# Layer 1 of a four-layer graph network: the adjacency is added to the weighted mask by accumulating transfers issued from GpSimd

**Profiler page.** The page is one execution under the profiler, slowest core; times in us unless marked ns, Lnnn a source line. Parts: engine busy times, 40 slices in busy tenths (PEclk is TensorE's granted clock), DMA queues, the critical chain, the costliest instruction groups (busy, mean ns, idle before and its releaser), DMA issues.

```text
span 560.8 us, 10184 instructions
## 1 busy us (share of the span) xinstructions
PE 526.7 (94%) x3346; PEld 470.5 (84%) x3346; DVE 382.4 (68%) x802; ACT 210.9 (38%) x345; POOL 102.7 (18%) x234
## 2 busy tenths in 40 slices
PE   1989999999999999999998999999999999999982
PEld 0569998999888888888886898988888898988881
DVE  3889868777888787888865555666665555566542
ACT  3478543444335434444322333333222233333220
POOL 0332433122111211111120001111111111111112
PEclk9999999999999999999999999999999999999996
DMA  8969865454342424232320222111222222211200
GB/s 349 413 242 393 346 231 216 150 192 181 130 171 76 150 75 150 81 144 93 132 76 0 77 77 84 58 46 75 84 84 84 84 75 84 84 50 49 81 9 22
DMA packets 13271, 72.86 MB, mean 130 GB/s; under 512 B 1856, under 2 KB 4160, under 8 KB 5184
## 3 DMA queue, kind: packets, MB, share of 16 engines
q1 hardware_dynamic: 12240, 68.04, 33.2%
q10 hardware_dynamic: 1008, 4.52, 2.0%
HBM read 70.46 MB, written 2.10 MB: 129 GB/s over the span
## 4 chain that ended last, share of the span: by engine, by line
PE 86%; DVE 7%; issue 2%; ACT 1%; POOL 1%; DMA 1%; ACTq 0%; DVEq 0%; POOLq 0%
PE psum L1107 19%; PE psum L1244 6%; PE psum L1146 5%; PE psum L1148 5%; PE psum L1147 5%; PE psum L1245 5%; PE psum L1246 5%; PE psum L1229 4%; PE psum L1089 3%; PE psum L1091 3%; PE psum L1090 3%; PE psum L1270 3%; PE psum L1193 2%; PE psum L1197 2%; PE psum L1138 2%; PE psum L1044 2%
## 5 line engine op out<-in xcount | busy, mean ns | idle before, releaser
L1107 PE MATMUL psum<-X,incidences 128*128 128x256 f32 x512 | 117.9, 379 | 1.2 <-DVE incidences L724 1.2
L1107 PEld LDWEIGHTS psum<-X,incidences 128*128 128x128 f32 x512 | 95.0, 190 | 13.4 <-issue 1.7
L593 ACT ACTIVATE part_hi<-psum 128x512 fp32r<-128x512 f32 x64 | 36.5, 596 | 160.7 <-PE psum L1229 160.7
L1244 PE MATMUL psum<-opA_hi,part_hi 128*128 128x256 f32 x256 | 77.9, 304 | 3.7 <-DVE part_lo L860 2.6
L1246 PE MATMUL psum<-opA_hi,part_lo 128*128 128x256 f32 x256 | 72.3, 282 | 0.0
L1245 PE MATMUL psum<-opA_lo,part_hi 128*128 128x256 f32 x256 | 72.3, 282 | 0.0
L860 DVE TENSOR_TENSOR part_lo<-psum,part_hi 128x512 fp32r<-128x512 f32 x64 | 42.7, 688 | 28.8 <-ACT part_hi L593 28.8
L1244 PEld LDWEIGHTS psum<-opA_hi,part_hi 128*128 128x128 f32 x256 | 48.7, 190 | 9.4 <-issue 5.9
L1089 PE MATMUL psum<-opA_hi,part_hi 128*128 128x256 f32 x192 | 54.5, 284 | 1.9 <-DVE part_lo L693 1.9
L1146 PE MATMUL psum<-keyT_hi,q_hi 128*128 128x512 f32 x128 | 53.4, 417 | 2.5 <-DVE q_lo L801 1.4
L1090 PE MATMUL psum<-opA_lo,part_hi 128*128 128x256 f32 x192 | 54.3, 283 | 0.0
(11 more groups left out here) (148 smaller groups left out, 1005.8 us busy)
## 6 DMA issues: line engine op xcount, KB each, us to landing
raw<-adjT_dram SPq DMA_DIRECT2D x30, 1024.0 KB, 4.8
raw<-adj_dram SPq DMA_DIRECT2D x22, 1024.0 KB, 4.8
X<-adj_dram SPq DMA_DIRECT2D x6, 1024.0 KB, 5.8
X<-adjT_dram SPq DMA_DIRECT2D x2, 1024.0 KB, 15.9
XT<-xT_dram ACTq DMA_DIRECT2D x1, 2048.0 KB, 19.5
X<-x_dram SPq DMA_DIRECT2D x2, 1024.0 KB, 6.4
out_dram<-out_tile SPq DMA_DIRECT2D x16, 128.0 KB, 1.7
stage<-hwvT_dram ACTq DMA_DIRECT2D x1, 512.0 KB, 6.6
```

The lines of the kernel that those rows point to most:

```text
L1107: last = nc.tensor.matmul(acc_weighted[s], inc[s][:, j * P:(j + 1) * P], X[:, j, :], start=j == 0, stop=j == TILES - 1)
L1244: nc.tensor.matmul(attended, hi, opA_hi[:, j, :], start=j == 0, stop=False)
```

**Timings so far.**

- median of 3 runs: 562.65 us
- the profiled execution: own time, span: 562.75 us, 560.8 us
- granted TensorE clock, mean of the span: 0.991 of full speed
- TensorE matmuls busy: 526.7 us (94% of the span)
- VectorE busy: 382.4 us (68%)
- ScalarE busy: 210.9 us (38%)
- GpSimd busy: 102.7 us (18%)
- L1107, layer 1's products: 117.9 us of TensorE, first start 146.6, last start 288.4 us
- L719, heads: 32 pieces of 128x1024: 38.8 us of VectorE, 1212 ns each
- L724, the additions: 32 pieces of 128x1024: 39.2 us of VectorE, 1225 ns each
- TensorE from 230 to 270 us: 40.00 us busy, granted clock 1.00
- last of 40 slices (the idle end): TensorE busy 0.2, granted clock 0.6

**Computes.**

```python
def _L1_gnn_ref(cur, incidence_m):
    mask = incidence_m > 0
    head = mask.astype(incidence_m.dtype)
    head = head / jnp.maximum(jnp.sqrt(jnp.sum(head * head, axis=-1, keepdims=True)), EPS)
    inc = incidence_m + head
    edge_fea = inc @ cur
    edge_degree = jnp.sum(inc, axis=-1, keepdims=True)
    return edge_fea / edge_degree
...
x = _layernorm(x + _L0_gnn_ref(x, adj, L0_gnn_weight), axis=-1)
x = _layernorm(x + _L1_gnn_ref(x, adj), axis=-1)
x = _layernorm(x + _L2_gnn_ref(x, adj, adj, ...), axis=-1)   # attention, adj added to the scores
x = _layernorm(x + _L3_gnn_ref(x, adj, ...), axis=-1)        # masked attention, 8 heads
```

**Modification.** Layer 1's `heads` go straight into `inc[s]`, and the addition of `raw[s]` is done there by two transfers of 512 KB per tile, from SBUF to SBUF, that add onto their destination and that GpSimd issues. TensorE waits for both of a tile's transfers before its first product of the tile, and SyncE waits for them before it loads over `raw[s]`. GpSimd's work in layer 1 is put in another order around them: rows of tile t-2, transposed rows of t-3, the transfers of tile t, the norm of t-1. The buffer `heads` is gone, and `edges` takes its place.

```diff
--- before.py
+++ after.py
@@ -112,12 +112,11 @@
         opA_hi = sb("opA_hi", [P, TILES, D], F32R)
         opA_lo = sb("opA_lo", [P, TILES, D], F32R)
         with nc.sbuf_tensor("opB_hi", [P, TILES, D], F32R) as opB_hi, \
-                nc.sbuf_tensor("opB_lo", [P, TILES, D], F32R) as opB_lo, \
-                nc.sbuf_tensor("edges", [P, CHUNKS, BLK], F32R) as edges:
+                nc.sbuf_tensor("opB_lo", [P, TILES, D], F32R) as opB_lo:
             pass
         X2 = sb("X2", [P, TILES, D])
         incidences = sb("incidences", [P, 2, N])
-        heads = sb("heads", [P, N])
+        edges = sb("edges", [P, CHUNKS, BLK], F32R)
         keyT_hi = sb("keyT_hi", [P, DC, N], F32R)
         keyT_lo = sb("keyT_lo", [P, DC, N], F32R)
         raw = sb("raw", [P, 2, N])
@@ -226,7 +225,7 @@
         row_summed, row_counted = sem("row_summed"), sem("row_counted")
         held_lo_done, held_summed, held_row, held_column, held_taken = (
             sem(n) for n in ("held_lo", "held_summed", "held_row", "held_column", "held_taken"))
-        dve_held, pe_held = sem("dve_held"), sem("pe_held")
+        dve_held, pe_held, pool_held, sp_held = (sem(f"{n}_held") for n in ("dve", "pe", "pool", "sp"))
         consts, ones_ready, ident_ready = sem("consts"), sem("ones_ready"), sem("ident_ready")
         xw_done, wvo_ps, wvo_ready = sem("xw_done"), sem("wvo_ps"), sem("wvo_ready")
         norms_done, degree_step, flag_step = sem("norms_done"), sem("degree_step"), sem("flag_step")
@@ -242,6 +241,8 @@
         L2 = named("l2", "in0 in1 q_ps qf q_hi q_lo scores masked mx nmax exp tr_ps w_hi w_lo attended "
                          "rsum y stats mv veps rstd xn rows xT_ps xT xT_all mixed "
                          "y3 stats3 mv3 veps3 rstd3 out stored0 stored1")
+
+        added = [sem(f"l1_added{s}") for s in range(2)]
 
         G = named("l3", "weights key_ps key_hi key_lo value_ps value_hi value_lo adj_in q_ps qf q_hi q_lo "
                         "scores penalty taken masked mx exp tr_ps w_hi w_lo attended rsum head head_t_ps head_t mixed "
@@ -336,7 +337,9 @@
             def blocks1(t, s):
                 if isinstance(t, int) and t < 2:
                     sp.wait_ge(L0["lo"], (TILES - HELD - 1 + t) * CHUNKS)
-                wait(sp, L1["inc"], (t - 1) * 2)
+                if active(t, 2):
+                    sp.wait_ge(added[s], loaded(t - 2, s) * 2)
+                    own_instruction(sp, sp_held)
                 wait(sp, L1["signs"], t - 1)
                 sp.dma_start(raw[:, s, :], adjT[tile_cols(t), :]).then_inc(L1[f"in{s}"], 16)
 
@@ -349,7 +352,7 @@
                     sp.dma_start(out[tile_cols(u), :], out_tile[:, s, :]).then_inc(L2[f"stored{s}"], 16)
                 if active(t, 0):
                     if isinstance(t, int) and t < 2:
-                        sp.wait_ge(L1["inc"], (TILES - 1 + t) * 2)
+                        sp.wait_ge(added[t], loaded(TILES - 2 + t, t) * 2)
                         sp.wait_ge(L1["signs"], TILES - 1 + t)
                     wait(sp, L2["tr_ps"], (t - 1) * CHUNKS)
                     sp.dma_start(raw[:, s, :], adj[tile_cols(t), :]).then_inc(L2[f"in{s}"], 16)
@@ -421,18 +424,34 @@
                 pool.wait_ge(L["xn"], t + 1)
                 nc.gpsimd.tensor_copy((X2 if L is L1 else X)[:, t, :], xn[:, s, :]).then_inc(L["rows"], 1)
 
+            def add_weights(t, s):
+
+                for k in range(2):
+                    cols = slice(k * HALF, (k + 1) * HALF)
+                    pool.wait_ge(L1["heads"], t * 2 + k + 1)
+                    own_instruction(pool, pool_held)
+                    pool.dma_start(inc[s][:, cols], raw[:, s, cols], accum_op=ALU.add).then_inc(added[s], 16)
+
             def step0(t, s):
+                if isinstance(t, int) and t == TILES - 1:
+                    add_weights(0, 0)
                 norm_scale(L0, t, s)
 
-            over_tiles(pool, step0)
+            over_tiles(pool, step0, tail=2)
 
             def step1(t, s):
-                norm_scale(L1, t, s)
-                keep_rows(L1, t, s)
-                pool.wait_ge(L1["xT"], t + 1)
-                nc.gpsimd.tensor_copy(XT[:, :, tile_cols(t)], xT_tile[:, s, :, :]).then_inc(L1["xT_all"], 1)
-
-            over_tiles(pool, step1)
+                if active(t, 2):
+                    keep_rows(L1, t - 2, s)
+                if active(t, 3):
+                    u = t - 3
+                    pool.wait_ge(L1["xT"], u + 1)
+                    nc.gpsimd.tensor_copy(XT[:, :, tile_cols(u)], xT_tile[:, 1 - s, :, :]).then_inc(L1["xT_all"], 1)
+                if active(t, 0) and not (isinstance(t, int) and t == 0):
+                    add_weights(t, s)
+                if active(t, 1):
+                    norm_scale(L1, t - 1, 1 - s)
+
+            over_tiles(pool, step1, lag=3, peel=4)
 
             def step2(t, s):
                 if active(t, 1):
@@ -717,11 +736,9 @@
                     dve.wait_ge(L1[f"in{s}"], loaded(t, s))
                     dve.wait_ge(L1["rc_ps"], t + 1)
                 nc.vector.scalar_tensor_tensor(
-                    heads[:, cols].rearrange("p (j i) -> p j i", i=P), part.rearrange("p (j i) -> p j i", i=P), 0.0,
+                    inc[s][:, cols].rearrange("p (j i) -> p j i", i=P), part.rearrange("p (j i) -> p j i", i=P), 0.0,
                     rc_out[s].rearrange("p (o i) -> p o i", o=1).broadcast_to([P, HALF // P, P]),
                     ALU.is_gt, ALU.mult).then_inc(L1["heads"], 1)
-                dve.wait_ge(L1["heads"], t * 2 + k + 1)
-                nc.vector.tensor_tensor(inc[s][:, cols], part, heads[:, cols], ALU.add).then_inc(L1["inc"], 1)
 
             def step0(t, s):
                 for q, chunk in enumerate(next_split(t, s)):
@@ -759,6 +776,7 @@
             nc.vector.tensor_tensor(edge_deg[:, :], head_sum[:, :], deg[:, :], ALU.add).then_inc(degree_step, 1)
             dve.wait_ge(degree_step, 3)
             nc.vector.reciprocal(redge[:, :], edge_deg[:, :]).then_inc(degree_step, 1)
+            dve.wait_ge(degree_step, 4)
 
             dve.wait_ge(w_in, 16 * len(later_weights))
 
@@ -1100,8 +1118,8 @@
 
             def incidence_sum(t, s, q):
 
-                if q % 2 == 0:
-                    pe.wait_ge(L1["inc"], t * 2 + q // 2 + 1)
+                if q == 0:
+                    pe.wait_ge(added[s], loaded(t, s) * 2)
                 for k in range(SUB):
                     j = q * SUB + k
                     last = nc.tensor.matmul(acc_weighted[s], inc[s][:, j * P:(j + 1) * P], X[:, j, :],
```

**Predicted.** The prediction took TensorE to bound layer 1, at 9.11 us per tile. It added 81 us for tiles 3 to 15, about 7 us at the first tile and 4 us at tile 2 to 562.65 us: 655 us, range 620 to 705.

**Outcome.** The kernel now needs 21.7% more time.

| | before | after |
|---|---|---|
| median of 4 runs | 562.74 us | 684.92 us (683.04 to 686.36) |
| ratio to before | | 1.217 (95% interval 1.213 to 1.220) |
| span of the profiled execution | 560.8 us | 684.5 us |
| VectorE busy | 382.4 us | 343.9 us |
| mean granted TensorE clock | 0.991 | 0.915 |

A forecast was written before the change was run, and what follows sets the result against it.

The forecast's parts named there:

- VectorE's additions are off the path: Layer 1: TensorE bounds it and VectorE has slack, so the 1.22 us additions leaving VectorE buy nothing by themselves.
- A loop of 7.33 us to the value product, 2.70 us to the second heads and D to the landing: Layer 1, tiles 3 to 15: waiting for both halves closes this loop; each tile grows by 0.92 us plus heads-to-landing time.
- D: Layer 1: time from second heads formed to their transfer landed, including GpSimd's issue; an estimate, taken as 5.3 us.
- The guess that the destination's read-back lifts the landing from 3.0 towards 4.8 us: Layer 1's 512 KB transfers: 3.0 us by a load-store line; reading the destination may bring it near 4.8 us.
- Tiles 3 to 15 grow by 6.2 us each, 81 us in all: Layer 1's steady tiles: 13 tiles, each longer by 0.92 us plus 5.3 us from heads to landing, 81 us.
- a way to 700 us: Layer 1: granted TensorE clock falling in the new gaps, as at the kernel's idle end, would give about 700 us.
- The start: 7 us at the first tile and 4 us at tile 2: Layer 1's start: the first tile, now waiting for both halves, adds about 7 us, tile 2 about 4 us.
- Sum: Whole kernel: 562.65 us before plus 92 us of growth in layer 1 gives 655 us.
- The two side cases: Heads-to-landing time in layer 1: 3.3 us would give about 625 us in all, 8 us about 700 us.
- The rival, two buffers hide the transfer: Layer 1: second heads formed during preceding tile's products, TensorE stays busy, time stays 562 us; same 0.02, faster 0.01.

**Why the time came out as it did.**

The main cause: the change makes TensorE wait, ahead of a tile's first product, for the transfer of the tile's second half, and that half is formed only behind the value operands of an earlier tile, which need a product that TensorE makes within the preceding tile. So the issue and landing of a transfer lie bare in every tile from 3 on: 5.9 to 6.1 us of idle TensorE (6.4 at tile 3) where there was none, and a slow clock behind it. With the two halves awaited each where it is used, and the same transfers, the kernel took 626.08 us in place of 684.92; with the original additions on VectorE and only the wait for both halves put in, the kernel before rose from 562 to 614.05 us. The new order of GpSimd's work was not taken back by itself in any run, but the steady tile adds up without it, as the second point shows.

Point by point:

- *VectorE's additions are off the path.* Right. VectorE's busy time fell by 38.5 us, but in the kernel before TensorE was never idle in the steady stretch of layer 1, so nothing there could become shorter by it.
- *A loop of 7.33 us to the value product, 2.70 us to the second heads and D to the landing.* Right, in size too. When TensorE's gap was filled with idle-time products so that its clock held, a tile took 15.33 us; the prediction's sum is 9.11 + 6.2 = 15.3 us. One of those tiles splits into 7.40 us to the end of the value product, 2.70 us to the end of the second heads and 5.16 us to the next tile's first product.
- *D, issue and landing, 5.3 us.* About right: 5.1 us. The heads of a steady tile end at 242.15 us and the next tile's products start at 247.29 us: about 0.6 us to the issue and 4.5 us to landing. The guess that the destination's read-back lifts the landing from 3.0 towards 4.8 us was borne out: with a plain copy in its place it fell from 4.5 to 2.9 us, and the kernel to 660.36 us.
- *Tiles 3 to 15 grow by 6.2 us each, 81 us in all.* This term was too small, and it is the step that failed in size: they grew by 17.28 - 9.11 = 8.17 us, 106 us in all. The missing 2 us per tile is TensorE's clock. The prediction left it out of the sum and named it only as a way to 700 us. Behind each 6 us gap the granted clock was 0.50 for the next 4 us, so that the first quarter of the tile took 3.75 us in place of 1.89. With the gap filled the kernel took 660.7 us: 24 us are the clock's. In its section on how the clock oscillates in real kernels, the Trainium skill's "TensorE: Matmul & The Clock Gate" tells of a kernel in which every burst of products starts slow since each waits for a transfer; the trace agrees, with 3.71 to 3.78 us for the first quarter of every tile from 3 to 15.
- *The start: 7 us at the first tile and 4 us at tile 2.* Tile 0 started 7.8 us late and tile 2 a further 7.3 us late, 15.1 us in all, not 11. The part left out is tile 1 (4.0 us), whose two transfers ran beside each other and beside a block load and landed 9.3 and 10.6 us after their issue.
- *Sum.* 106 + 15 = 121 us of the measured 122; the prediction had 81 + 11 = 92. The measured 684.92 us lies within the range given, 620 to 705, in its upper part. The two side cases were rounded outwards: put into the same sum, a D of 3.3 us gives 628 us and one of 8 us gives 690 us, where about 625 and 700 were said.
- *The rival, two buffers hide the transfer.* It did not happen with the order on VectorE as it was. It did not fully happen either when both halves were formed ahead of the value operands and awaited one by one: 598.17 us, still 36 us above before. Then the first half's transfer takes 6.1 to 7.7 us to land in most tiles, in place of 4.5. The block load beside it is what stretches it: with the other half's transfer issued 1.1 us behind it and the load begun 2.7 us ahead, one landed in 4.6 us, and with hardly anything but a load beside it another took 6.4 us. In the changed kernel the steady transfers land in 4.5 us only because the loop lets nothing else run then.

**What to carry to other kernels.**

When work moves from an engine to a transfer, look first at what the transfer's result is awaited by and what its input waits for: if the consumer's own earlier product is in that chain, issue and landing are paid in full at every step, however idle the transfer engines are. Merging two waits into one, ahead of the first use, can cost more than the moved work (here 52 us, with no transfer moved at all). Where a gap opens on TensorE, price the clock with it: look in the trace at the first products behind the gap, and fill the gap with idle-time products to measure its share.

**What the runs showed of the hardware.**

- An SBUF-to-SBUF transfer of 512 KB issued by GpSimd lands 2.9 us after its issue as a copy and 4.5 us when it adds onto its destination, alone; two of them beside a 1,024 KB load took 7.6 us, and the load 5.8 us in place of 4.8 (medians). Beside the load alone such a transfer took 6.4 us and the load 7.1 us. On GpSimd one issue of an accumulating transfer took mostly 0.86 to 0.89 us, one of a copy 0.57 us (median).
- TensorE's granted clock fell behind gaps of only 2.08 us, but not behind all of them: in the kernel before with only the wait for both halves put in, tiles with the same gap took 11.45 us or 13.14 us, at a clock of 1.00 or of 0.57 to 0.69 in the 4 us behind the gap. Behind gaps of 0.35 us it held. It also held behind gaps of 0.8 to 1.9 us in the changed kernel with both halves formed early, while in the kernel with only the wait put in a gap of 1.87 us was followed by a first quarter of 3.40 us in place of 1.89.
